# W2 of the second expert bank in the place of the first bank's W1, interleaved banks, earlier edge preparation, later register loads

**Profile.** How to read it: one execution, slowest core, us unless ns; L and a number is a source line. 1 busy time by engine, 2 the same in 40 slices (tenths; PEclk the granted TensorE clock), 3 DMA queues, 4 the chain that set the end, 5 groups by cost and what they waited for, 6 DMA issues and landing times. The chain is left out here.

```text
span 863.0 us, 13246 instructions
## 1 busy us (share of the span) xinstructions
PE 745.0 (86%) x4069; PEld 541.6 (63%) x4070; DVE 509.9 (59%) x1207; ACT 227.0 (26%) x456; POOL 85.2 (10%) x109
## 2 busy tenths in 40 slices
PE   4998995899999986989899994999994998986886
PEld 2655553685867865656667773776762787864564
DVE  4487887666210566487677772577762773467432
ACT  3511112413122111500132221222223673011331
POOL 7000000000000001454011020000005310000000
PEclk9999996899999987999999998899997899999899
DMA  9900000000030000936377253222226211100011
GB/s 313 407 32 1 1 1 2 1 1 0 4 117 0 1 1 4 356 119 231 105 227 222 88 136 118 64 86 86 73 72 208 81 44 36 63 0 0 25 49 46
DMA packets 40203, 73.80 MB, mean 86 GB/s; under 512 B 3711, under 2 KB 13763, under 8 KB 40026
## 3 DMA queue, kind: packets, MB, share of 16 engines
q1 hardware_dynamic: 35010, 57.18, 19.3%
q0 software_dynamic: 4736, 15.49, 5.8%
q10 hardware_dynamic: 408, 0.50, 0.2%
HBM read 47.65 MB, written 25.51 MB: 85 GB/s over the span
## 5 line engine op out<-in xcount | busy, mean ns | idle before, releaser
L308 PE MATMUL PS<-hot_key_a,hot_w_a 128*128 128x160 bf16 x972 | 88.0, 233 | 11.5 <-DVE hot_w_a L202 8.1
L308 PEld LDWEIGHTS PS<-hot_key_a,hot_w_a 128*128 128x128 bf16 x972 | 72.6, 98 | 36.9 <-issue 28.9
L202 DVE TENSOR_TENSOR hot_w_a<-hot_src_a,part 128x768 bf16<-128x768 bf16 x162 | 85.5, 553 | 7.4 <-DVE hot_key_a L195 5.3
L409 PE MATMUL PS<-XT,w_gate 128*128 128x256 f32 x320 | 83.6, 388 | 1.8 <-ACT G L416 1.8
L427 PE MATMUL PS<-w_gnn,XT 128*128 128x512 f32 x160 | 78.5, 620 | 2.0 <-DMA w_gnn<-in_gnn_w 2.0
L1521 PE MATMUL PS<-W,xgT 128*128 x272 | 69.0, 399 | 1.5 <-ACT xgT L1610 1.5
L1536 PE MATMUL PS<-W,hT 128*128 x136 | 65.4, 603 | 1.4 <-ACT hT L1619 1.4
L409 PEld LDWEIGHTS PS<-XT,w_gate 128*128 128x128 f32 x320 | 55.5, 190 | 8.3 <-ACT G L416 2.2
L308 PEld LDWEIGHTS PS<-hot_key_c,hot_src_c 128*128 128x128 bf16 x324 | 26.5, 102 | 48.3 <-DVE hot_key_c L195 28.5
L1521 PEld LDWEIGHTS PS<-W,xgT 128*128 128x128 f32 x272 | 51.2, 199 | 8.2 <-issue 2.2
L308 PE MATMUL PS<-hot_key_c,hot_src_c 128*128 128x160 bf16 x324 | 41.5, 245 | 13.2 <-DVE hot_key_c L195 12.7
(11 more groups left out here) (271 smaller groups left out, 1313.2 us busy)
## 6 DMA issues: line engine op xcount, KB each, us to landing
routed<-zeros SPq DMA_DIRECT2D x2, 4352.0 KB, 25.5
xg<-routed SPq DMA_DIRECT2D x34, 256.0 KB, 2.6
expert_out<-yo SPq DMA_DIRECT2D x34, 256.0 KB, 2.1
W<-in_W_sp SPq DMA_DIRECT2D x16, 512.0 KB, 8.1
X<-in_x SPq DMA_DIRECT2D x8, 512.0 KB, 5.9
W<-in_W_fq SPq DMA_DIRECT2D x8, 512.0 KB, 4.7
W<-in_W_fq POOLq DMA_DIRECT2D x8, 512.0 KB, 5.7
w_gnn<-in_gnn_w SPq DMA_DIRECT2D x2, 1024.0 KB, 13.3
```

Source lines behind the costliest of these rows:

```text
L202: return dve.tensor_tensor(to.rearrange("p r (m t) -> p r m t", t=2), hot.rearrange("p r (m t) -> p r m t", t=2), pairs(part[:, m, :, :, : ...
L308: mm = pe.matmul(self.bank(i, p)[:, 0:KW], rows[:, r, :], self.hot_key[:, p, r, :], start=(j == 0 and (s == 0 or not self.weighted)), stop ...
L409: m = pe.matmul(PS[4 + g % 2][:, 0:CH], w_gate[l][:, k, g * P:(g + 1) * P], XT[:, k, ds(c * CH, CH)], start=(k == 0), stop=(k == KD - 1))
```

**Starting point.**

| | before |
|---|---|
| median of 3 runs | 864.1 us |
| the profiled execution, its time | 864.78 us |
| its span | 863.0 us |
| TensorE matmul busy | 745.0 us (86%) |
| VectorE busy | 509.9 us (59%) |
| ScalarE busy | 227.0 us (26%) |
| mean granted TensorE clock | 0.947 |
| TensorE busy, 120 to 160 us | 25.5 of 40 us |
| TensorE busy, 520 to 540 us | 10.2 of 20 us |

**Computes.**

```python
x = x + _L0_gnn_ref(_layernorm(x), edge_index, ...)   # two graph convolutions over the edges
x = x + _L0_ffn_ref(_layernorm(x)[None], ...)[0]      # shared expert and two banks of 8 experts
x = x + _L1_gnn_ref(_layernorm(x), edge_weight, ...)  # edge attention, the same edges
x = x + _L1_ffn_ref(_layernorm(x)[None], ...)[0]

# the graph convolution
h = x @ W.T
msg = norm[:, None] * h[src]
out = segment_sum(msg, dst) + b
g = sigmoid(x @ Wr.T + br)
return (1.0 - g) * x + g * out

# one bank, called with the sp and then the fq weights
logits = x2 @ Wr + br
probs = softmax(logits)
expert = argmax(probs)
buf = zeros.at[slot].add(xd)
h = gelu(einsum('ecd,edf->ecf', buf, W1) + b1[:, None, :])
out = einsum('ecf,efd->ecd', h, W2) + b2[:, None, :]
y = out[slot] * gate
```

**Modification.** In the first layer VectorE prepares the edge tables before it normalizes tiles 6 to 9, TensorE turns the tables after tile 5, tiles 4 to 9 are turned through PSUM banks 4 and 5, and edge steps are placed ahead of every gate and projection matmul from chunk 0's gates on. In all graph sums the window registers are loaded behind the issue of the source one-hot. In the banks, W2 of the second is loaded into the memory of the first's W1, its b1 into that of the first's W2; the tail of bank one and the head of bank two are interleaved on every engine; the register with a tile's expert is loaded along with the window registers of the tile before.

```diff
@@ -235,6 +236,7 @@
                     after(dve, self.cells, self.steps * (b - 1))
                     src = self.hot_src[:, p, :, :]
                 one_hot(dve, src, pairs(srow, q, PAIR)).then_inc(self.rows, 1)
+                load()
                 if self.weighted:
                     after(dve, self.cells, self.steps * (b - 1))
                 else:
@@ -271,21 +273,27 @@
                 dve.tensor_tensor(window, window, self.bank(i, p)[:, 0:KW].rearrange("p (b w) -> p b w", w=W),
                                   ALU.add).then_inc(self.added, 1)
 
-            def sums(self, dve, b, n, p, last=False):
+            def sums(self, dve, b, n, p, last=False, load_too=lambda: None):
 
                 if not self.regs:
                     self.regs.extend(dve.alloc_register(f"first_dst{i}{self.tag}") for i in range(LOADS))
+                base = []
                 for k in range(n):
-                    if PAIR * k % LOADS == 0:
-                        base = self.bases(dve, PAIR * b + PAIR * k, min(LOADS, PAIR * (n - k)))
+
+                    def load():
+                        if PAIR * k % LOADS == 0:
+                            base[:] = self.bases(dve, PAIR * b + PAIR * k, min(LOADS, PAIR * (n - k)))
+                        if k == 0:
+                            load_too()
 
                     def add(i):
                         self.add(dve, b + k, i, (p + k) % 2, base[(PAIR * k + i) % LOADS])
                     if last and k == n - 1:
+                        load()
                         for i in range(PAIR):
                             add(i)
                     else:
-                        self.make(dve, b + (k + 1), (p + k + 1) % 2, add)
+                        self.make(dve, b + (k + 1), (p + k + 1) % 2, add, load)
 
             def products(self, pe, b, n, p):
@@ -873,9 +880,7 @@
                     root_of(2)
                     stats_of(4)
                     root_of(3)
-                    norm(3)
                     root_of(4)
-                    norm(4)
 
                     ch = Chain(dve, step)
                     dve.wait_ge(edges_in, 9 * 16)
@@ -897,6 +902,9 @@
                     ch.wait()
                     dve.tensor_copy(srowr, lo32).then_inc(keys, 1)
                     dve.tensor_tensor(keyr, keyr, past, ALU.add).then_inc(keys, 1)
+                    norm(6)
+                    norm(7)
+                    norm(8)
 
                     dve.wait_ge(spans_T, 3)
                     assert ch.mark(dve.tensor_copy(first[:, :], PS[0][0:1, 0:Q])) == FIRST
@@ -907,12 +915,14 @@
                     dve.tensor_scalar(fl[:, 2:3], fl[:, 1:2], 0.0, -1.0, ALU.max, ALU.mult).then_inc(wmax, 1)
                     ch.wait()
 
+                    dve.wait_ge(tables, 2)
+                    dve.wait_ge(consts, 5)
+                    graph.make(dve, 0, 0)
+
                     cr = Chain(dve, crowd)
                     dve.wait_ge(spread, 1)
                     cr.mark(dve.tensor_scalar(near[:, :], PS[0][0:Q, 384:384 + Q], est[:, 0:1], None, ALU.subtract))
-                    dve.wait_ge(tables, 2)
-                    dve.wait_ge(consts, 5)
-                    graph.make(dve, 0, 0)
+                    norm(9)
                     dve.wait_ge(cleared, NT + 1)
                     graph.sums(dve, 0, ROUND, 0)
 
...
@@ -983,27 +994,28 @@
                     save(3)
                     norm(5)
                     root_of(3)
+                    root_of(4)
                     save(4)
                     save(5)
-                    root_of(4)
-                    for t in range(6, NT):
-                        save(t)
-                    act.wait_ge(consts_in, 16)
-                    save_projected(0)
-                    for g in range(KD - 1):
-                        gate_out(act, 0, 0, g, gate_mm, gated)
                     for i, tab in enumerate((srow, key)):
                         act.wait_ge(tables_T, i + 1)
                         act.copy(tab[:, :, :, :], PS[1 + i][:, 0:SUB * Q].rearrange("p (j q) -> p q j", j=SUB).unsqueeze(
                             3).to_broadcast([P, Q, SUB, 2])).then_inc(tables, 1)
                     act.wait_ge(tables_T, 3)
                     act.copy(wexp[:, :, :], PS[3][:, 0:SUB * Q].rearrange("p (j q) -> p q j", j=SUB)).then_inc(tables, 1)
-                    gate_out(act, 0, 0, KD - 1, gate_mm, gated)
+                    save_projected(0)
+                    save(6)
+                    save(7)
                     act.wait_ge(wmax_all, 1)
                     act.copy(negmax[:, :], PS[0][:, 508:509]).then_inc(weights, 1)
+                    save(8)
+                    save(9)
                     act.wait_ge(weights, 1)
                     act.wait_ge(tables, 3)
                     act.activation(wexp[:, :, :], wexp[:, :, :], ACT.Exp, bias=negmax[:, 0:1]).then_inc(weights, 1)
+                    act.wait_ge(consts_in, 16)
+                    for g in range(KD):
+                        gate_out(act, 0, 0, g, gate_mm, gated)
                     for c in range(1, NC):
                         save_projected(c)
                         for g in range(KD):
@@ -1030,8 +1044,8 @@
                     steps = iter((b, s) for b in range(BATCHES) for s in range(PAIR))
 
                     def edges(k):
-                        b, s = next(steps)
-                        graph.multiply(pe, b, s, b % 2)
+                        for b, s in islice(steps, 1):
+                            graph.multiply(pe, b, s, b % 2)
 
                     pe.wait_ge(consts, 4)
                     for t in range(4):
@@ -1040,16 +1054,7 @@
                     project_tile(0, 0)
                     turn(4)
                     turn(5)
-                    project_tile(0, 1)
-                    turn(6)
-                    turn(7)
-                    pe.wait_ge(gate_in[0], 16)
-                    gate_logits(pe, 0, 0, 0, gate_mm, gated)
-                    turn(8)
-                    turn(9)
-                    gate_logits(pe, 0, 0, 1, gate_mm, gated)
-                    gate_logits(pe, 0, 0, 2, gate_mm, gated)
-                    pe.wait_ge(saved, NT)
+                    pe.wait_ge(saved, 4)
                     pe.wait_ge(spans, 1)
                     for i in range(3):
                         pe.transpose(PS[0][0:1, 128 * i:128 * i + Q], est[:, i:i + 1], ident[0:Q, 0:Q]).then_inc(spans_T, 1)
@@ -1058,29 +1063,34 @@
                         for j in range(SUB):
                             tr = pe.transpose(PS[1 + i][:, j * Q:(j + 1) * Q], tab[:, j * P:(j + 1) * P], ident[0:Q, 0:Q])
                         tr.then_inc(tables_T, 1)
+                    project_tile(0, 1)
+                    turn(6)
                     pe.wait_ge(step, FIRST + 2)
                     pe.matmul(PS[0][0:Q, 384:384 + Q], ones[0:1, 0:Q], first[:, :], start=True, stop=True).then_inc(spread, 1)
-                    gate_logits(pe, 0, 0, 3, gate_mm, gated)
+                    turn(7)
+                    turn(8)
                     pe.wait_ge(wmax, 1)
                     pe.wait_ge(crowd, 1)
                     pe.matmul(PS[0][:, 508:509], ones[0:1, :], fl[:, 2:3], start=True, stop=True).then_inc(wmax_all, 1)
+                    turn(9)
+                    pe.wait_ge(gate_in[0], 16)
+                    pe.wait_ge(saved, NT)
+                    pe.wait_ge(tables, 3)
+                    pe.wait_ge(weights, 1)
+                    for g in range(KD):
+                        gate_logits(pe, 0, 0, g, gate_mm, gated, edges)
                     for c in range(1, NC):
+                        if c == 2:
+                            pe.wait_ge(crowd, CROWD)
+                        for j in range(TPC):
+                            project_tile(c, j, edges)
                         if c == 1:
-                            project_tile(c, 0)
-                            pe.wait_ge(tables, 3)
-                            pe.wait_ge(weights, 1)
-                            project_tile(c, 1, edges)
-                        else:
-                            for j in range(TPC):
-                                project_tile(c, j, edges)
+
+                            pe.wait_ge(crowds, 1)
+                            pe.wait_ge(proj_saved, TPC * c + 1)
+                            pe.transpose(PS[6][0:1, 384:384 + Q], est[:, 4:5], ident[0:Q, 0:Q]).then_inc(crowd_T, 1)
                         for g in range(KD):
-                            if c == 2 and g == 0:
-                                pe.wait_ge(crowd, CROWD)
                             gate_logits(pe, 0, c, g, gate_mm, gated, edges)
-                        if c == 1:
-                            pe.wait_ge(crowds, 1)
-                            pe.wait_ge(gated, KD * (c + 1))
-                            pe.transpose(PS[4][0:1, 384:384 + Q], est[:, 4:5], ident[0:Q, 0:Q]).then_inc(crowd_T, 1)
                         if c == 2:
```

(198 more changed lines are left out.)

172 lines of the change are left out of this document (39 added, 133 removed).

**Outcome.** The kernel now needs 3.6% less time.

The changed kernel took 833.5 us, the median of 4 runs (830.5 to 834.6); the kernel before took 863.7 us beside it (862.9 to 866.3). The ratio is 0.964 with a 95% interval of 0.961 to 0.967, about 30 us less.

The account below looks back on a forecast made before the run. The prediction saw TensorE held by VectorE's edge steps and one-hots, and by the pause between banks. First layer 8 + 3, pause 15 and expert tiles 3 made 29 us off 864: 835 us, range 827 to 846.

Parts of the forecast that it names:

- The pause: Between the two expert banks: alternating the banks' turns, activations and products was to take 15 us less.
- The forecast chain: At the change of banks: alternating work of both banks, counted from 523 us in steady-tile durations, was to end near 532 us.
- The second bank's W2: At the change of banks: its last load, now following the last up product, was to be there at about 530 us, just in time.
- First layer: Edge products: matmuls moved between steps and edges prepared early were to save 8 us, register loads hidden behind source one-hots perhaps 3 us.
- Register loads in the expert tiles: Expert tiles: hiding 0.56 of 1.07 us ahead of a source one-hot was to save likely 3 us, at most 8.1 us.
- The other side: Expert tiles: two register reads ahead of the key one-hot hold TensorE 1 us longer in 32 tiles, 870 us; slower 0.01.

**Why the prediction was right, and which of its terms were off.**

Forecast were 835 us, with a range of 827 to 846 us; measured were 833.5 us. The sum was 8 + 3 us in the first layer, 15 us between the banks and 3 us in the expert tiles. That it came within 2 us is in part luck: the pause was put 1.3 us too high and the expert tiles 3.6 us too low, and these errors offset each other.

- **The main cause of the outcome.** The kernel got 30 us faster (863.7 to 833.5 us, ratio 0.964, 0.961 to 0.967), and the largest part is the pause between the two expert banks. With the banks' part of the change alone the kernel took 850.9 us against 864.1 us, 13.2 us less. With the register loads alone it took 855.3 us, 8.8 us less, and with the first layer's part alone 858.2 us, 5.9 us less. The three add up to 27.9 us of the 30. The other 2 us are inside the noise, as the 95% intervals of the three gains are 4 to 6 us wide.
- **The pause, forecast at 15 us: right in its mechanism, 1.3 us too high.** The step was that the second bank's tile is loaded and processed in the gaps of bank one's tail. From bank one's last up product (a tile multiplied by W1) to bank two's first steady tile (one with edge products between its matmuls) it took 26.3 us before and 12.6 us after, 13.7 us less. Of the 26.3 us, 7.8 us were TensorE waiting for the tile's load, which SyncE gave out only when the last store had landed (it waited 4.1 us for that). From 536 to 547 us the granted clock was 0.50, and an up product took 3.78 us instead of 1.93 us. The forecast chain, counted from the same up product, was 11 us long (521 to 532 us). The 1.6 us that it lacked are nearly all in three short waits of TensorE: 0.60 and 0.59 us for the copies of two turned tiles, and 0.34 us for the load of the third.
- **The second bank's W2, forecast to land just in time: right, with time to spare.** W2 of the second bank now goes into the memory of the first bank's W1, so its last load follows the last up product. It went out at 505.10 us. With the 5.2 us that such a load took in this trace I estimate that it landed at 510.3 us, 5.1 us ahead of the first steady tile, and no wait for it is seen. With W2 loaded over the first bank's W2 instead, and the interleaving kept, the kernel took 836.9 us, 3.5 us more than the median of the changed kernel (the intervals of the two ratios, 0.965 to 0.970 and 0.961 to 0.967, meet), and in its trace TensorE stood 3.02 us before the first steady tile of bank two. The place of W2 is the smaller part of the pause's gain, the interleaving the larger.
- **First layer, forecast at 8 us from order and 3 us from register loads: right in the marks of the traces.** C is the matrix of edge counts that this layer builds. With the first layer's part alone the last addition to C came 7.5 us earlier; with register loads alone the last product came 3.6 us earlier; with both, the last addition came 10.5 us earlier. In the whole time the first layer's part alone gave 5.9 us, and its interval of 4.3 to 9.8 us holds the 8. The reason given was that 11 us of projection and gate matmuls move into the steps between the products. This was right in kind. With the first chunk's gates taken out of those steps again, the last product came 3.3 us later (136.3 instead of 133.0 us; 134.3 us in a second trace with the changed first layer), though the first product started 6.3 us later: a third to a half of what moved shows at the end. That TensorE and VectorE pace the steps in turn is my reading of it; the run also moved a small check of the edges, and what each of the two gave was not measured.
- **Register loads in the expert tiles, forecast at 3 us: the step that was mis-sized, and for a reason.** With the register loads alone moved the two banks took 6.6 us less (104.4 to 100.5 us and 100.9 to 98.2 us). The forecast took the gain from the window registers: 0.56 us hidden of the 1.07 us ahead of a source one-hot. It also took most of the 8.1 us that TensorE waited for weighted one-hots as wait that would stay. With the loads alone moved 6.6 us of the 8.1 went. But in that trace the idle time ahead of the one-hots hardly shrank: 18.8 us ahead of the source one-hots became 0.6 us there and 17.3 us ahead of the key one-hots, and from a tile's bias to its key one-hot it took 1.45 us in the mean, before 1.47 us. What went is the read of the tile's expert, 0.36 to 0.92 us ahead of a bias, which the forecast left out. The idle time ahead of the 34 biases that no releaser explains fell from 13.9 to 0.4 us. The bias, and all that VectorE does for the tile behind it, comes earlier by that. The trace points to this read; no run moved it alone.
- **The other side, 870 us because the reads now stand ahead of the key one-hot and hold TensorE: it did not happen.** The wait is there, up to 1.52 us before a key one-hot and 18.2 us in all, of which the profile puts 7.4 us down to TensorE's products. But it stands in the place of 18.8 us that were ahead of the source one-hots before, and TensorE does not wait longer for it: its wait for weighted one-hots fell from 8.1 to 2.2 us.
- **The clock, which the forecast left out.** In the 13 us before the last C product ended, the granted clock was 0.64 before and 1.00 after. It goes with the edge steps left over behind the gates, between which TensorE waits: from 130 to 143 us it was 0.54 with the register loads alone and 0.58 with the first chunk's gates taken out of the steps, which both leave such steps, and 0.91 with the first layer's part alone, which leaves none. Little of the gain is the clock's there, as TensorE waited for VectorE between these steps anyway (0.68 us at the lower clock). In the trace of the changed kernel the next 8 us ran at 1.00 too and the product that counts edges took 6.11 us instead of 7.49 us. With the second bank's W2 loaded over the first's, which leaves the first layer as it is in the changed kernel, those 8 us ran at 0.79 and the counting product took 7.66 us. So that gain belongs to one execution, which is also the fastest of its four, and not to the change for sure; it explains part of why the traces differ by 34.2 us and the medians by 30. The Trainium skill, page "TensorE: Matmul & The Clock Gate", section "Part 1: The HAM clock gate (the "warmup" mystery)", says that throttled is the default state, that activity lifts it, and that the same kernel meets it differently from run to run. On the last point these traces agree, with 1.00 and 0.79 for the same first layer.

**What to carry to other kernels.**

A pipeline that is drained and filled again at a border costs its full depth, and more if its loads stand behind its stores: count from the last full tile to the next full tile, and let the two ends interleave. A register read on an engine's queue is worth moving when it stands ahead of an instruction for which another engine waits, as the read of the tile's expert did ahead of the bias. Moved only from one instruction to the next on the same path it can leave the idle time there, as with the window registers in the expert tiles, though the same move gave 3.6 us in the first layer: look at where the idle time went, and not only at where it was. Work moved into the gaps of a stage that two engines pace in turn brings back only part of its length, here a third to a half.

**What the runs showed of the hardware that I had not expected.**

- A wait of 2.35 us on TensorE was followed by the lower clock. Windows of the changed kernel (core 0: us, then PE, PEld, DVE, ACT, POOL busy, PEclk, DMA share, GB/s):

```profile
44.00:54.00 10.00, 9.96 (x49) 5.23 (x50) 8.17 (x21) 1.06 (x2) 0.00 (x0) 1.00 0.05 20
54.00:58.40 4.40, 2.07 (x13) 1.16 (x11) 2.34 (x9) 0.59 (x1) 0.00 (x0) 1.00 0.02 4
58.40:62.00 3.60, 3.59 (x16) 2.56 (x17) 2.89 (x8) 0.47 (x1) 0.00 (x0) 0.57 0.01 2
62.00:72.00 10.00, 9.01 (x60) 6.10 (x59) 8.85 (x24) 1.42 (x3) 0.00 (x0) 0.98 0.00 0
```

  The mean of 0.57 from 58.4 to 62 us comes right behind that wait, and a pair of gate matmuls took 1.14 us instead of 0.64 us, so the engine was at 1.2 GHz for most of it, not at 2.4 GHz. The same wait did the same in two more traces: 2.53 us with the first layer's part alone, then 0.54 in the next 3.6 us, and 2.35 us with the second bank's W2 loaded over the first's, then 0.63. In the run with no edges in the first chunk's gates a wait of 1.31 us left the clock at 1.00.
- Hiding the window registers' read behind a one-hot that is already running did not shorten a tile's path in the expert banks. Before the change up to 1.08 us of idle time stood ahead of a tile's source one-hot and none ahead of the key one-hot. After it none stood ahead of the source one-hot and up to 1.52 us ahead of the key one-hot, which started as long after the bias as before (1.47 us in the mean of 31 tiles in both traces). Part of the wait ahead of the key one-hot is for TensorE's products, so how long the reads themselves took there is not known. In the first layer, where each one-hot is followed by an addition to C, the same move did help: the idle time ahead of source one-hots and additions fell from 19.6 to 15.8 us, and the last product came 3.6 us earlier.
